# Feed-forward weights of one layer loaded together, and the layer norm's scale and bias applied on VectorE

**Profiler page.** The page is one execution under the profiler, slowest core; times in us unless marked ns, Lnnn a source line. Parts: engine busy times, 40 slices in busy tenths (PEclk is TensorE's granted clock), DMA queues, the critical chain, the costliest instruction groups (busy, mean ns, idle before and its releaser), DMA issues.

```text
span 4639.7 us, 114920 instructions
## 1 busy us (share of the span) xinstructions
PE 3975.2 (86%) x46974; PEld 2229.3 (48%) x46974; DVE 3239.4 (70%) x5256; ACT 2547.9 (55%) x3722; POOL 1192.4 (26%) x1015
## 2 busy tenths in 40 slices
PE   3688888888888888866668999999997499999997
PEld 1355555555555555534444555555554133333333
DVE  7688989988888889754423666656664676767772
ACT  4356666666666666551123555555554266666665
POOL 0265555555556555400000000000000011111110
PEclk6889999999999999965567999999999699999999
DMA  0122222222222222200000000000000301000000
GB/s 17 66 57 71 70 62 75 70 68 67 66 73 67 59 77 65 57 13 18 19 10 16 4 3 2 4 4 3 4 1 7 114 9 27 19 18 18 18 1 14
DMA packets 85326, 166.49 MB, mean 36 GB/s; under 512 B 23336, under 2 KB 37336, under 8 KB 83568
## 3 DMA queue, kind: packets, MB, share of 16 engines
q1 hardware_dynamic: 84816, 159.13, 13.1%
HBM read 40.60 MB, written 8.52 MB: 11 GB/s over the span
## 4 chain that ended last, share of the span: by engine, by line
PE 63%; DVE 14%; issue 11%; ACT 8%; DMA 1%; POOL 1%; SPq 1%; DVEq 0%; POOLq 0%; ACTq 0%
PE banks L517 6%; PE banks L1262 5%; PE banks L2202 5%; PE banks L1233 4%; PE banks L1245 4%; PE banks L596 4%; PE banks L612 3%; PE banks L558 3%; PE banks L575 2%; ACT arena L2340 2%; PE banks L632 2%; PE banks L2176 2%; PE banks L549 2%; PE banks L2160 2%; PE banks L640 1%
## 5 line engine op out<-in xcount | busy, mean ns | idle before, releaser
L2414 DVE TENSOR_REDUCE arena<-banks 128x2 f32<-128x1024 f32 x512 | 613.9, 1222 | 278.2 <-PE banks L2167 140.9
L2340 ACT ACTIVATE arena<-banks 128x1024 f32<-128x1024 f32 x512 | 522.4, 1024 | 282.7 <-PE banks L2183 146.9
L963 POOL TENSOR_TENSOR arena<-arena 128x512 f32<-128x512 f32 x384 | 423.9, 1125 | 716.6 <-DVE arena L848 709.1
L967 POOL TENSOR_TENSOR arena<-arena 128x1024 f32<-128x1024 f32 x192 | 533.2, 2777 | 15.1
L1415 DVE CUSTOM_DVE_ANT_0 arena<-arena,banks 128x512 f32<-128x512 f32 (+3 forms) x640 | 361.7, 603 | 235.3 <-issue 233.8
L1358 ACT ACTIVATE arena<-banks 128x512 f32<-128x512 f32 (+3 forms) x320 | 170.0, 531 | 418.0 <-PE banks L1245 417.3
L517 PE MATMUL banks<-arena 128*128 128x512 f32 x768 | 358.3, 611 | 30.9 <-ACT arena L689 24.0
L2202 PE MATMUL banks<-arena 128*32 128x256 f32 x4096 | 334.4, 393 | 17.4 <-issue 11.8
L1350 ACT ACTIVATE arena<-arena 128x128 f32<-128x128 f32 (+15 forms) x256 | 328.5, 1285 | 11.4 <-DVE arena L1427 6.2
L1233 PE MATMUL banks<-arena 64*128 64x512 f32 (+3 forms) x1280 | 325.6, 582 | 8.8 <-issue 7.5
L2515 POOL MEMSET arena<- 128x8 f32 x1 | 0.1, 105 | 1261.2 <-DVE xn L180 1261.2
(11 more groups left out here) (432 smaller groups left out, 7589.1 us busy)
## 6 DMA issues: line engine op xcount, KB each, us to landing
arena<-arena SPq DMA_DIRECT2D x768, 64.0 KB
arena<-arena SPq DMA_DIRECT2D x96, 384.0 KB, 3.6
arena<-arena SPq DMA_DIRECT2D x96, 128.0 KB, 3.4
arena<-in_lf_wqkv SPq DMA_DIRECT2D x6, 1024.0 KB, 5.4
arena<-features_k SPq DMA_DIRECT2D x32, 128.0 KB
arena<-arena SPq DMA_DIRECT2D x8, 512.0 KB
arena<-features_q SPq DMA_DIRECT2D x16, 216.0 KB
arena<-in_lf_wqkv SPq DMA_DIRECT2D x6, 512.0 KB, 4.0
```

What stands on the lines that cost most here:

```text
L963: nc.gpsimd.tensor_tensor(r[:, :, e * H2:(e + 1) * H2], q[:, j, :, (1 - e) * H2:(2 - e) * H2], s[:, j, 1, e * H2:(e + 1) * H2].unsqueeze(1 ...
L967: nc.gpsimd.tensor_tensor(a, a, lf_rb, ALU.add).then_inc(S("lf_rot" + x), 1)
L2340: nc.scalar.activation(bi_PT[n % 4], PS[:, 2 * bi_slot("S", n):2 * bi_slot("S", n) + 2].rearrange("p a b -> p (a b)"), ACT.Exp).then_inc(S ...
L2414: nc.vector.tensor_reduce(bi_max[j % 2][:, t, :, c], PS[:, 2 * slot:2 * slot + 2], AX.X, ALU.max).then_inc(S("bi_mx"), 1)
```

**Old kernel.**

- time, median of 3 (lowest to highest): 4642.87 us (4641.52 to 4644.89)
- profiled execution: own time / span: 4641.52 / 4639.7 us
- busy share PE, DVE, ACT, POOL over the span: 86%, 70%, 55%, 26%
- 450 to 750 us, inside the stage: PE, DVE, ACT, POOL busy of 300 us: 263.90, 265.85, 198.54, 177.79 us
- granted TensorE clock there: 1.00

**Reference program.**

```python
def ffn_layer(x, g, b, W1, b1, W2, b2):      # the part that the change touches
    x = shift_tokens(x)                      # half of the features from the token before
    x = layernorm(x) * g + b
    a, gate = split(x @ W1 + b1)             # 128 -> 2 x 341
    return (a * gelu(gate)) @ W2 + b2        # 341 -> 128

for l in range(6):
    x = attn_layer(x, Wqkv[l], q_scale[l], k_scale[l], Wo[l]) + x
    x = ffn_layer(x, ...) + x
```

**Modification.** The four groups of feed-forward loads become one: W1, W2 and a table of nine vectors are counted on one semaphore, and their loads stand in SyncE's step after the window copies, behind the wait for the last output of the old layer (`lf_y`). The users of W1, of the gate biases and of the norm's scale and bias wait for all three loads; W2 and the output bias have no wait of their own. The output bias moves from the W2 table to the vectors. The norm's scale and bias move from a ScalarE activation to a VectorE multiply-and-add right behind the normalising product. The diff is whole, with its last hunk (the layout on the host) left out.

```diff
--- before.py
+++ after.py
@@ -357,10 +357,9 @@
         lf_wv = arena.f32(INNER)
         lf_wo = arena.f32_3(8, P)
         lf_w1 = arena.f32(2 * FF)
-        lf_w2b = arena.f32(3 * P + 1)
-        lf_w2 = lf_w2b[:, 0:3 * P].rearrange("p (a b) -> p a b", a=3)
+        lf_w2 = arena.f32_3(3, P)
         lf_qsk = arena.f32(4 * DH)
-        lf_vec = arena.f32(8)
+        lf_vec = arena.f32(9)
         lf_tab = arena.f32_3(NB, 4 * DH)
         lf_one = arena.f32(2)
         lf_irep = arena.bf16(P)
@@ -428,15 +427,10 @@
         def lf_load_wo(sp, l):
             sp.dma_start(lf_wo, d["lf_wo"][l].rearrange("o p a b -> (o p) a b")).then_inc(S("lf_wo_in"), 16)
 
-        def lf_load_up(sp, l):
-            sp.dma_start(lf_w1, d["lf_w1"][l].rearrange("o p f -> (o p) f")).then_inc(S("lf_w1_in"), 16)
-            sp.dma_start(lf_vec[:, 0:2], d["lf_vec"][l].rearrange("o p f -> (o p) f")[:, 0:2]).then_inc(S("lf_w1_in"), 16)
-
-        def lf_load_gate(sp, l):
-            sp.dma_start(lf_vec[:, 2:8], d["lf_vec"][l].rearrange("o p f -> (o p) f")[:, 2:8]).then_inc(S("lf_b1_in"), 16)
-
-        def lf_load_down(sp, l):
-            sp.dma_start(lf_w2b, d["lf_w2"][l].rearrange("o p f -> (o p) f")).then_inc(S("lf_w2_in"), 16)
+        def lf_load_ffn(sp, l):
+            sp.dma_start(lf_w1, d["lf_w1"][l].rearrange("o p f -> (o p) f")).then_inc(S("lf_wf_in"), 16)
+            sp.dma_start(lf_w2, d["lf_w2"][l].rearrange("o p a b -> (o p) a b")).then_inc(S("lf_wf_in"), 16)
+            sp.dma_start(lf_vec, d["lf_vec"][l].rearrange("o p f -> (o p) f")).then_inc(S("lf_wf_in"), 16)
 
         def lf_sp(sp):
             for n, t in (("lf_tab", lf_tab), ("lf_one", lf_one), ("lf_irep", lf_const[:, 0:P]), ("lf_mask", lf_const[:, P:P + 2 * CH])):
@@ -446,9 +440,7 @@
             lf_load_scales(sp, first)
             lf_load_v(sp, first)
             lf_load_wo(sp, first)
-            lf_load_up(sp, first)
-            lf_load_gate(sp, first)
-            lf_load_down(sp, first)
+            lf_load_ffn(sp, first)
             sp.wait_ge(S("lf_zeroed"), 1)
 
             def shift_v(n, l):
@@ -481,22 +473,16 @@
                 if more and s == NB:
                     sp.wait_ge(S("lf_vmm"), l * NB + NB)
                     lf_load_v(sp, following)
-                if more and s == NB + 8:
-
-                    sp.wait_ge(S("lf_amm"), l * 12 + 12)
-                    lf_load_up(sp, following)
                 if lf_live(s - 1, end):
                     shift_v(s - 1, l)
-                if more and s == NB + 8:
-                    sp.wait_ge(S("lf_h"), l * 12 + 12)
-                    lf_load_gate(sp, following)
-                    sp.wait_ge(S("lf_y"), l * NCH + 2 * NCH)
-                    lf_load_down(sp, following)
                 if lf_live(s - 2, end):
                     pair_windows(s - 2, l)
                 if more and s == NB + 3:
                     sp.wait_ge(S("lf_wo"), l * NB + NB)
                     lf_load_wo(sp, following)
+                if more and s == NB + 8:
+                    sp.wait_ge(S("lf_y"), l * NCH + 2 * NCH)
+                    lf_load_ffn(sp, following)
 
             lf_steps(sp, step)
 
@@ -626,15 +612,13 @@
                 if m == 0 and j == 0:
                     pe.wait_ge(S("lf_xf"), l * NCH + (c + 1))
                     if c % NCH == 0:
-                        pe.wait_ge(S("lf_w1_in"), (l + c // NCH) * 32 + 32)
+                        pe.wait_ge(S("lf_wf_in"), (l + c // NCH) * 48 + 48)
                 f0, k = FT[m]
                 f = f0 + FF * (1 - j)
                 nc.tensor.matmul(PS[0:k, 6 + j], lf_w1[:, f:f + k], lf_xc, start=True, stop=True).then_inc(S("lf_amm" if j else "lf_gmm"), 1)
 
             def down(c, l):
                 pe.wait_ge(S("lf_h"), l * 12 + (3 * c + 3))
-                if c % NCH == 0:
-                    pe.wait_ge(S("lf_w2_in"), (l + c // NCH) * 16 + 16)
                 for m in range(3):
                     k = FT[m][1]
                     mm = nc.tensor.matmul(PS[:, 7], lf_w2[0:k, m], lf_G[m][0:k], start=(m == 0), stop=(m == 2))
@@ -757,21 +741,15 @@
                 act.wait_ge(S("lf_lnv"), l * NCH + (c + 1))
                 nc.scalar.activation(lf_sx, lf_sx, ACT.Exp, scale=-0.5).then_inc(S("lf_dev"), 1)
 
-            def affine(c, l):
-                act.wait_ge(S("lf_xhat"), l * NCH + (c + 1))
-                if c % NCH == 0:
-                    act.wait_ge(S("lf_w1_in"), (l + c // NCH) * 32 + 32)
-                nc.scalar.activation(lf_xc, lf_xc, ACT.Identity, scale=lf_vec[:, 0:1], bias=lf_vec[:, 1:2]).then_inc(S("lf_xf"), 1)
-
             def gate(c, m, l):
                 nc.scalar.preload_act_table_set(GELU_SET)
                 if m == 0 and c % NCH == 0:
-                    act.wait_ge(S("lf_b1_in"), (l + c // NCH) * 16 + 16)
+                    act.wait_ge(S("lf_wf_in"), (l + c // NCH) * 48 + 48)
                 if c >= 1:
                     act.wait_ge(S("lf_o"), l * NCH + c)
                 k = FT[m][1]
                 act.wait_ge(S("lf_gmm"), l * 12 + (3 * c + m + 1))
-                nc.scalar.activation(lf_G[m][0:k], PS[0:k, 6], ACT.Gelu, bias=lf_vec[0:k, 5 + m:6 + m]).then_inc(S("lf_gelu"), 1)
+                nc.scalar.activation(lf_G[m][0:k], PS[0:k, 6], ACT.Gelu, bias=lf_vec[0:k, 6 + m:7 + m]).then_inc(S("lf_gelu"), 1)
 
             def step(l, s, end):
                 c, j, ffn = lf_chunk(s, end)
@@ -781,8 +759,6 @@
                     squares(s, l)
                 if s > 8 and lf_chunk(s - 1, end)[2] and j != 1:
                     nc.scalar.preload_act_table_set(LN_EXP_SET)
-                if ffn and j == 1:
-                    affine(c, l)
                 if lf_live(s - 1, end):
                     keep_q(s - 1, l)
                 if lf_live(s, end):
@@ -883,23 +859,23 @@
 
             def normed(c, l):
                 dve.wait_ge(S("lf_dev"), l * NCH + (c + 1))
+                if c % NCH == 0:
+                    dve.wait_ge(S("lf_wf_in"), (l + c // NCH) * 48 + 48)
                 nc.vector.tensor_tensor(lf_xc, lf_xc, lf_sx, ALU.mult).then_inc(S("lf_xhat"), 1)
+                dve.wait_ge(S("lf_xhat"), l * NCH + (c + 1))
+                nc.vector.tensor_scalar(lf_xc, lf_xc, lf_vec[:, 0:1], lf_vec[:, 1:2], ALU.mult, ALU.add).then_inc(S("lf_xf"), 1)
 
             def product(c, m, l):
                 k = FT[m][1]
                 dve.wait_ge(S("lf_gelu"), l * 12 + (3 * c + m + 1))
-                if m == 0 and c % NCH == 0:
-                    dve.wait_ge(S("lf_b1_in"), (l + c // NCH) * 16 + 16)
                 dve.wait_ge(S("lf_amm"), l * 12 + (3 * c + m + 1))
-                nc.vector.scalar_tensor_tensor(out=lf_G[m][0:k], in0=PS[0:k, 7], scalar=lf_vec[0:k, 2 + m:3 + m], in1=lf_G[m][0:k],
+                nc.vector.scalar_tensor_tensor(out=lf_G[m][0:k], in0=PS[0:k, 7], scalar=lf_vec[0:k, 3 + m:4 + m], in1=lf_G[m][0:k],
                                                op0=ALU.add, op1=ALU.mult).then_inc(S("lf_h"), 1)
 
             def out_(c, l):
                 f = c % NCH
                 dve.wait_ge(S("lf_o"), l * NCH + (c + 1))
-                if c % NCH == 0:
-                    dve.wait_ge(S("lf_w2_in"), (l + c // NCH) * 16 + 16)
-                nc.vector.scalar_tensor_tensor(out=ck(lf_y[:, 1:T + 1], f), in0=PS[:, 7], scalar=lf_w2b[:, 3 * P:3 * P + 1], in1=ck(lf_y2[:, 1:T + 1], f),
+                nc.vector.scalar_tensor_tensor(out=ck(lf_y[:, 1:T + 1], f), in0=PS[:, 7], scalar=lf_vec[:, 2:3], in1=ck(lf_y2[:, 1:T + 1], f),
                                                op0=ALU.add, op1=ALU.add).then_inc(S("lf_y"), 1)
 
             def step(l, s, end):
```

More of the change, by code:

```diff
@@ L2611, in layout @@
     w2[:, :FF] = f["L0_ffn_W2"]
-    o["lf_w2"] = np.concatenate([w2.reshape(D, 3, P, P).transpose(0, 2, 1, 3).reshape(D, P, 3 * P), f["L0_ffn_b2"][:, :, None]], 2)
+    o["lf_w2"] = w2.reshape(D, 3, P, P).transpose(0, 2, 1, 3)
     b1 = np.zeros((2, D, 3 * P), np.float32)
@@ L2615, in layout @@
     b1 = b1.reshape(2, D, 3, P).transpose(0, 2, 1, 3).reshape(6, D, P)
-    o["lf_vec"] = np.concatenate([np.stack([f["L0_ffn_ln_g"], f["L0_ffn_ln_b"]]), b1]).transpose(1, 2, 0)
+    o["lf_vec"] = np.concatenate([np.stack([f["L0_ffn_ln_g"], f["L0_ffn_ln_b"], f["L0_ffn_b2"]]), b1]).transpose(1, 2, 0)
     half = np.arange(0, DH, 2, dtype=np.float32)
```

**Outcome.** Slower: a run takes 0.91% more time than it did.

| | before | after |
|---|---|---|
| time, median of 4 (lowest to highest) | 4642.19 us (4640.5 to 4644.89) | 4684.90 us (4681.85 to 4686.91) |
| span of the profiled execution | 4639.7 us | 4679.7 us |

The changed kernel is slower: ratio 1.0091, 95% interval 1.0074 to 1.0108, or 42.7 us by the medians and 40.0 us by the two profiled spans.

What follows compares the result with a forecast made beforehand. Steps of about 18 us were taken as bound by VectorE and TensorE handing their end to each other. Late weights 43 us, clock 7 us and affine 10 us sum to 60 us: 4703 us, range 4680 to 4722.

Steps and rivals of the forecast that it cites:

- The wait: At a layer boundary, VectorE's normalising product waits some 10.2 us for weights issued behind eight window copies, holding all VectorE work.
- What comes back within the step: Behind the wait, with GpSimd idle, VectorE's scalar maximum needs 0.5 us instead of 2.03 us, the product 0.69 us.
- TensorE's clock: At the five boundaries TensorE idles; a fall of its clock may add 1 to 2 us each, say 7 us.
- The affine: Moved from ScalarE to VectorE: 0.5 us in each of the other 19 chunks, 10 us, after the maximum's wait absorbs most.
- The strongest way to no loss: Slack in the next steps absorbs the late weights and ScalarE's 24 times 0.82 us return: about 4625 us; same 0.03, faster 0.02.
- late weights: At each of five layer boundaries the reduction behind the maximum (L854) starts 8.5 us later, 43 us in all.

**Why the prediction was right: the late loads held VectorE at each layer boundary.**

**The main cause.** At the boundary between two layers the joint load of the feed-forward weights is issued behind eight window copies, which themselves wait for the last transpose of the step. In the changed kernel the copies are issued from 622.60 to 627.80 us, the load's last part from 629.13 us, and it lands at 631.7 us. VectorE had nothing else in its order and stood for 8.98 us; over five boundaries it stood for 48.5 us, and the five steps took 38.5 us longer (for example 24.73 us for 17.75 us). That is most of the measured 42.7 us (4684.90 against 4642.19 us). With the same joint load moved ahead of the copies, still behind the old layer's last output, the kernel took 4646.69 us against 4641.74 us (ratio 0.9999, interval 0.9987 to 1.001) and the wait was gone. With the load between the transpose and the copies the kernel took 4666.72 us, and the five steps were longer by 17.9 us. So the loss comes from the place in SyncE's order: 17.9 of the 38.5 us stay when the load only waits for the transpose, the other 20.6 us come with the copies' issues ahead of it, and none that shows comes from counting three loads together.

The Trainium skill, DMA: Bandwidth & Descriptors, Rules for kernel authors, advises to issue a DMA early and to wait on its semaphore late, so that the fixed cost of its setup is hidden. This case agrees: the last load took 2.56 us from issue to landing, visible at each boundary when issued late, and hidden when it was issued 6.4 us before the transpose's end.

**The wait.** The prediction put the weights' landing 10.3 us behind the start of the copies: 5.9 us for the eight issues, 1.4 us for the three issues of the load, 3.0 us for the landing. At the first boundary it was 9.1 us: 5.2 us, 1.3 us until the third issue began, and 2.56 us from there to the landing. At the other four it was 9.6 to 10.2 us, because one of the eight copies took 1.4 to 1.7 us to issue instead of 0.6 us, as here at the second (timeline of the kernel after):

```profile
929.49 1.61 SPq L461 DMA_DIRECT2D arena<-arena  x1
...
935.90 0.69 DVE L864 TENSOR_TENSOR arena<-arena 128x512 f32<-128x512 f32 x1 [10.03 <-DMA arena<-in_lf_vec]
```

So the copies were priced well on average (5.8 us), with some luck: the one step of the kernel before that the price was read from held such a long issue (1.52 us). What was mis-sized is the landing, by 0.4 us. VectorE stood 9.7 us on average, for 10.2 us predicted.

**What comes back within the step.** The prediction said that VectorE's scalar maximum, which takes 2.03 us while GpSimd works and ends with it, would be short when GpSimd is done. It took 0.18 us, where 0.5 us was counted, and the product took 0.69 us for 1.39 us. From the start of the copies to the next reduction (L854 before, L830 after) the distance went from 5.9 to 12.85 us: 7.0 us, where the prediction had 8.5 us; over the five boundaries it is 7.7 us on average. At each of them the step grew by its wait less 2.0 us (6.98, 8.03, 7.96, 7.46 and 8.07 us for waits of 8.98, 10.03, 9.95, 9.49 and 10.06 us), so 2.0 us came back where 1.7 us was predicted.

The Trainium skill, SBUF — State Buffer, section SBUF: two separate sides, says that GpSimd shares one pair of ports with those VectorE operations that run in a two-port mode or have two inputs in SBUF, as an exclusive lock held for a whole instruction. The trace agrees for the maximum: it stretched to 2.03 us and ended at 625.56 us, with GpSimd's addition at 625.52 us. For the two-input product it agrees too: beside GpSimd it took 1.39 us for 0.69 us and ended at 621.05 us, 0.55 us behind the GpSimd addition that was running when it began (617.28 to 620.50 us), and with the load between the transpose and the copies it took 2.14 us and again ended 0.55 us behind such an addition (630.97 and 630.42 us).

**TensorE's clock.** A fall was predicted at 1 to 2 us for each boundary, a price that rested on no row. The fall came: TensorE ended its last matmul at 629.3 us and stood idle for 7.88 us, and the granted clock was 1.00 from 620 to 630 us and 0.50 from 632 to 640 us, that is the lower of its two levels, 1.2 GHz for 2.4 GHz:

```profile
620.00:630.00 10.00, 9.02 (x151) 4.68 (x150) 2.70 (x3) 4.97 (x8) 8.63 (x6) 1.00 0.32 76
632.00:640.00 8.00, 2.79 (x4) 1.17 (x4) 7.82 (x8) 2.52 (x4) 0.00 (x0) 0.50 0.20 58
```

(these are stretches of the kernel after: us, busy us of PE, PEld, DVE, ACT and POOL, granted clock, DMA share, GB/s.) Four matmuls took 3.78 us for 1.98 us. Yet nothing of it reached the end: the predicted 7 us are the part of the sum that did not come. In the step looked at, VectorE's delay (6.97 us at the reduction behind the maximum) is the whole step's (24.73 less 17.75 us). TensorE was ready for its query and key projections 0.8 us later still, at 23.7 us behind the copies' first issue for 15.9 us, of which 7.0 us are VectorE's. That was taken up in the next step by the scalar maximum, which again ended with GpSimd: 1.44 us before, 0.62 us after, in steps of 17.08 and 17.07 us.

```profile
641.38 1.44 DVE L833 TENSOR_SCALAR arena<-arena 128x32 f32<-128x32 f32 x1
```

```profile
652.16 0.62 DVE L809 TENSOR_SCALAR arena<-arena 128x32 f32<-128x32 f32 x1
```

Nor does the clock show at the other four boundaries: the granted clock fell to 0.50 at each, and their steps grew by no more than VectorE's wait less the same 2.0 us. With the affine left on ScalarE it is otherwise: there TensorE's slowed value product (3.44 us for 1.98 us) lies in a chain that VectorE then waits for (0.66 us for TensorE ahead of its next transpose), and the clock may be part of that run's loss, which no run separates.

**The affine.** This is the other term that was mis-sized. The prediction counted 0.5 us for each of 19 chunks, 10 us. It was 0.17 us in 17 of them and nothing in the last two, 3.0 us. The mechanism that the prediction named worked more fully than it allowed: the affine takes 1.2 us under GpSimd's traffic, and the maximum behind it, which only waits for GpSimd to finish, gets shorter by nearly as much. With the affine alone moved, VectorE's new line took 27.3 us, the maximum fell from 105.8 to 82.9 us, and the kernel took 4647.96 us against 4641.74 us. ScalarE's relief of 0.82 us a chunk paid nothing that shows.

**The strongest way to no loss** was that slack in the next steps would take the wait up. It did not: apart from scatter of 1 to 3 us, a boundary step's delay stayed in every later step (the trace of the changed kernel is behind by 3.0 us ahead of the first boundary and 9.98 us behind it, 21.39 us behind the second and 39.54 us behind the fifth). That way's 4625 us was also summed loosely: 24 times 0.82 us below 4642.87 us is 4623 us. Which engine waits matters only in part. With only the loads merged late and the affine back on ScalarE, ScalarE stood for 36.4 us over the boundaries and the kernel took 4681.19 us against 4641.74 us; each boundary cost 5.8 us in that trace, for 7.7 us where VectorE waits. So moving the affine made the late weights dearer, by 1.9 us at each boundary, where elsewhere the move costs 0.17 us a chunk. The times of the parts add up within the scatter: by their ratios, 0.69% for the loads alone and 0.11% for the affine alone make 0.80%, for 0.91% of both; by medians they make 45.7 us, for 42.7 us.

So the predicted rise of 60 us, for 42.7 us measured, was too large in three terms: 43 us of late weights for 38.5 us, 7 us of clock for none that shows, and 10 us of affine for 3.0 us.

**What to carry to other kernels.**

A load is as early as everything in front of it in its issuing engine's order: count the waits and the issue time of the transfers ahead of it, here 5.2 to 6.1 us for eight small copies, before its landing time. Merging loads under one semaphore cost nothing that shows here while the joint issue lay more than a landing ahead of the first user (6.5 us for a landing of 2.7 us), and 38.5 us when it moved behind a late wait. And before an added operation is priced, see what the engine does next: here that was an operation that ended with another engine's, and most of the addition came back.

**What was not expected of the hardware.**

SyncE's issue of a 64 KB copy between tiles took 0.59 us, and one of each eight now and then up to 2.0 us, longer than the 0.35 us of a 341 KB load from memory. In these rows the time to issue does not follow the bytes; what makes one copy's issue long was not looked into.

A two-input product on VectorE of 128x512 took 0.69 us alone, 1.39 us beside GpSimd's work in many steps, and 2.14 us when it began inside one long GpSimd addition. So a shorter wait for the weights can be followed by a slower product, as in the run with the loads between the transpose and the copies.
